# The last row tile of a graph layer: seven products split off to a bank of their own, and the steps behind them taken in two column halves

## What was changed

On TensorE the convolution of tile 3 moves ahead of the attention of tile 2. The attention of tile 3 is reordered: its seven f_hi by r_hi and seven f_lo by r_hi products run first and signal that the sums with the denominator are there; its seven f_hi by r_lo products run last and go to bank `att[0]`, which tile 0 has left. On VectorE the last tile gets steps of its own: after alpha a first mix over 256 columns (bank `att[3]` by alpha, plus the gated convolution), then a second mix (bank `att[0]` by alpha, plus the first) in two halves of 128 columns. The tanh on ScalarE, the residual and the statistics are taken in the same two halves, and the two sets of statistics are combined by one aggregate as before.

```diff
@@ scalar: the tail of the last block, for it in range(IT)
-                tanh_mix(NB - 1, it)
+                if it < IT - 1:
+                    tanh_mix(NB - 1, it)
+                else:
+                    for h in range(2):
+                        act.wait_ge(half_mixed, h + 1)
+                        nc.scalar.activation(th[:, it, half(h)], mix_c[:, it, half(h)], ACT.Tanh,
+                                             scale=0.5).then_inc(half_tanh, 1)
@@ vector: den, rden and alpha2 of tile_steps become alpha_of(it), which tile_steps calls first
+            def last_tile_steps():
+
+
+                it, m = IT - 1, JT - 1
+                gates_of(it)
+                alpha_of(it)
+                dve.wait_ge(mixb_done, m + 1)
+                nc.vector.scalar_tensor_tensor(out=mix_a[:, it, :], in0=att[it][:, 0:D], scalar=alpha2[:, it:it + 1],
+                                               in1=mix_b[:, it, :], op0=ALU.mult, op1=ALU.add).then_inc(mixa_last, 1)
+                tile_norm_bias(it - 1)
+                dve.wait_ge(mixa_last, 1)
+                dve.wait_ge(low_high_done, 1)
+                for h in range(2):
+                    nc.vector.scalar_tensor_tensor(out=mix_c[:, it, half(h)], in0=att[0][:, half(h)],
+                                                   scalar=alpha2[:, it:it + 1], in1=mix_a[:, it, half(h)],
+                                                   op0=ALU.mult, op1=ALU.add).then_inc(half_mixed, 1)
+                for h in range(2):
+                    dve.wait_ge(half_tanh, h + 1)
+                    nc.vector.scalar_tensor_tensor(out=res[:, it, half(h)], in0=th[:, it, half(h)], scalar=0.5,
+                                                   in1=x_r[:, m, half(h)], op0=ALU.mult,
+                                                   op1=ALU.add).then_inc(half_res, 1)
+                    dve.wait_ge(half_res, h + 1)
+                    nc.vector.bn_stats(stats_last[:, h, :], res[:, it, half(h)]).then_inc(half_stats, 1)
+                dve.wait_ge(half_stats, 2)
+                mv_set = mark(nc.vector.bn_aggr(mv[:, it, :], stats_last[:]))
+                dve.wait_ge(dve_step, mv_set)
+                nc.vector.tensor_scalar(var_eps[:, it:it + 1], mv[:, it, 1:2], EPS_VAR, None,
+                                        ALU.add).then_inc(var_set, 1)
+
-            for it in range(IT):
-                if it == IT - 1:
-                    gates_of(it)
+            for it in range(IT - 1):
                 tile_steps(it)
+            last_tile_steps()
             normalise_last()
@@ tensor: the tail of the last block
             tail_adj(0)
-            for it in range(IT):
-                if it + 1 < IT - 1:
-                    tail_adj(it + 1)
-                if it == IT - 1:
-                    tail_adj(it)
+            for it in range(IT - 1):
+                tail_adj(it + 1)
                 for jt in range(JT - TAIL, JT):
...
+
+            it = IT - 1
+            for jt in range(JT - TAIL, JT):
+                nc.tensor.matmul(att[it][:, 0:HC], f_hi[:, jt % ST, it * P:(it + 1) * P], r_hi[:, jt, 0:HC],
+                                 start=False, stop=False, skip_group_check=True)
+                low_part(last, jt, it)
+            pe.wait_ge(mixc_done, last * IT + 1)
+            for jt in range(JT - TAIL, JT):
+                ins = nc.tensor.matmul(att[0][:, 0:D], f_hi[:, jt % ST, it * P:(it + 1) * P], r_lo[:, jt, 0:D],
+                                       start=(jt == JT - TAIL), stop=(jt == JT - 1), skip_group_check=True)
+            ins.then_inc(low_high_done, 1)
```

More of the change, by code:

```diff
@@ L144, in graph_layer @@
         stats = sb("stats", [P, IT, 6], F32)
+        stats_last = sb("stats_last", [P, 2, 6], F32)
         mean2 = sb("mean2", [P, IT], F32)
@@ L227, in graph_layer @@
         last_out = sem("last_out")
+        mixa_last = sem("mixa_last")
+        low_high_done = sem("low_high_done")
+        half_mixed = sem("half_mixed")
+        half_tanh = sem("half_tanh")
+        half_res = sem("half_res")
+        half_stats = sem("half_stats")
         stored = sem("stored")
@@ L261, in halves, with half @@
             return r[:, t, 0:2 * G0].rearrange("p (h d) -> p h d", h=2)[:, :, 0:D]
+        def half(h):
+            return slice(h * (D // 2), (h + 1) * (D // 2))
         def wait_sums(eng, b, it):
@@ L776, in gates_of, with alpha_of @@
                                         ALU.add).then_inc(gate_set, 1)
-            def tile_steps(it):
+            def alpha_of(it):
                 m, one = (NB - 1) * IT + it, slice(it, it + 1)
@@ L792, in tile_steps @@
                 dve.wait_ge(dve_step, alpha_set)
+            def tile_steps(it):
+                m, one = (NB - 1) * IT + it, slice(it, it + 1)
+                alpha_of(it)
                 mix_att(NB - 1, it, att[it][:, 0:D])
```

## What the kernel has to compute

```python
type_sum = adj @ x                                    # the same for both gates, as adj_a = adj_b = adj
attn_a = sigmoid(concat([type_sum, x], 1) @ Wa.T + ba)
attn_b = sigmoid(concat([type_sum, x], 1) @ Wb.T + bb)
h = x @ W_sa
scores = (h @ a_sa[0, :256])[:, None] + (h @ a_sa[0, 256:])[None, :]
e = where(adj != 0, exp(-leaky_relu(scores, 0.01)), 0.0)
x_a = (e / (sum(e, axis=1, keepdims=True) + 1e-5)) @ h
x_b = adj @ (x @ W_gcnb) + b_gcnb
y = x + sigmoid(attn_a * x_a + attn_b * x_b)
out = layernorm(y, axis=-1, eps=1e-5)                 # no weights
```

## Where the time went without the edit

| quantity | value |
|---|---|
| time, median of 3 runs | 182.41 us (182.26 to 183.12) |
| the profiled execution: its own time | 182.42 us |
| the profiled execution: span in the trace | 180.3 us |
| TensorE busy | 172.0 us, 95% of the span |
| VectorE busy | 144.5 us, 80% |
| ScalarE busy | 118.2 us, 66% |
| GpSimd busy | 19.1 us, 11% |
| granted TensorE clock, mean | 0.992 of full speed |

### One profiled run, no edit

One profiled execution on the slowest core, in us unless ns is written; L12 is line 12 of the kernel. 1 busy time (PEld: TensorE's weight loads), 2 busy tenths in 40 slices (PEclk: granted clock), 3 DMA queues, 4 the chain that ended last, 5 costly groups with the idle time before them and its releaser, 6 DMA issues.

```text
span 180.3 us, 4067 instructions
## 1 busy us (share of the span) xinstructions
PE 172.0 (95%) x1474; PEld 139.7 (77%) x1474; DVE 144.5 (80%) x307; ACT 118.2 (66%) x205; POOL 19.1 (11%) x32
## 2 busy tenths in 40 slices
PE   7999999999999999999999999999999999999950
PEld 2545564788888888888888888888888888888840
DVE  1799999599996743979978769799593979999783
ACT  2268737599955629489359793990996859727340
POOL 0041200212211200000130000004000000040111
PEclk9999999999999999999999999999999999999996
DMA  5969960699999986600003000000200000003001
GB/s 145 395 161 177 154 123 2 230 174 213 214 212 217 212 170 200 269 0 2 4 0 120 0 0 0 0 0 0 106 10 0 0 4 2 0 0 122 28 30 58
DMA packets 5646, 16.92 MB, mean 94 GB/s; under 512 B 1264, under 2 KB 2048, under 8 KB 5504
## 3 DMA queue, kind: packets, MB, share of 16 engines
q0 software_dynamic: 2304, 8.39, 24.5%
q1 hardware_dynamic: 3328, 8.34, 12.9%
HBM read 23.01 MB, written 2.11 MB: 139 GB/s over the span
## 4 chain that ended last, share of the span: by engine, by line
PE 89%; DVE 5%; issue 2%; ACT 2%; POOL 1%; POOLq 0%; DVEq 0%
PE gcn L928 15%; PE gcn L930 15%; PE att L944 15%; PE att L938 15%; PE att L940 15%; PE att L865 6%; PE gcn L865 3%; PE gcn L832 3%; ACT w_hi L383 1%; DVE x_parts L528 1%; DVE peaks_x L539 1%; ACT x_parts L378 1%; DVE x_t L697 1%; DVE stats L708 0%; DVE x_parts L704 0%
## 5 line engine op out<-in xcount | busy, mean ns | idle before, releaser
L938 PE MATMUL att<-r_hi,f_hi 128*128 128x257 f16 x256 | 61.6, 273 | 0.0
L940 PE MATMUL att<-r_lo,f_hi 128*128 128x256 f16 x256 | 61.5, 272 | 0.0
L928 PE MATMUL gcn<-r_hi,adj 128*128 128x258 f16 x256 | 60.0, 273 | 0.0
L930 PE MATMUL gcn<-r_lo,adj 128*128 128x258 f16 x256 | 59.8, 272 | 0.0
L502 DVE SCALAR_TENSOR_TENSOR f<-f,cap,adj 128x512 f32<-128x512 f32 x64 | 45.1, 747 | 18.2 <-ACT f L354 16.4
L944 PE MATMUL att<-r_hi,f_lo 128*128 128x257 f16 x256 | 44.9, 273 | 0.0
L354 ACT ACTIVATE f<-sl_wide,expo_b 128x512 f32<-128x512 f32 (+1 forms) x64 | 42.5, 714 | 1.1 <-DMA sl_wide<-sl_dram 1.1
L511 DVE TENSOR_TENSOR f_lo<-f,f_hi 128x1024 f16<-128x1024 f32 x32 | 39.0, 1221 | 3.2 <-ACT f_hi L361 2.5
L361 ACT CAST f_hi<-f 128x1024 f16<-128x1024 f32 x32 | 33.1, 1035 | 9.9 <-PE att L944 5.5
L944 PEld LDWEIGHTS att<-r_hi,f_lo 128*128 128x128 f16 x256 | 24.9, 97 | 3.5 <-DVE f_lo L511 0.3
L930 PEld LDWEIGHTS gcn<-r_lo,adj 128*128 128x128 f16 (+1 forms) x256 | 25.0, 98 | 3.3
(11 more groups left out here) (117 smaller groups left out, 143.3 us busy)
## 6 DMA issues: line engine op xcount, KB each, us to landing
adj<-in_adjT POOLq DMA_DIRECT2D x16, 512.0 KB, 6.9
x_r<-in_xrows SPq DMA_DIRECT2D x1, 2048.0 KB, 7.8
out_dram<-x_r SPq DMA_DIRECT2D x3, 512.0 KB, 2.7
x_t<-in_xT SPq DMA_DIRECT2D x2, 512.0 KB, 6.3
sl_wide<-sl_dram SPq DMA_DIRECT2D x1, 768.0 KB, 5.1
x_t<-in_xT SPq DMA_DIRECT2D x1, 640.0 KB, 7.8
w_f<-in_w SPq DMA_DIRECT2D x1, 512.0 KB, 4.9
out_dram<-x_r SPq DMA_DIRECT2D x4, 128.0 KB, 1.8
```

What stands on the lines that cost most here:

```text
L928: nc.tensor.matmul(gcn[it][:, 0:GC], a, r_hi[:, jt, G0:RC], start=(jt == 0), stop=False, skip_group_check=True)
L930: return nc.tensor.matmul(gcn[it][:, 0:GC], a, r_lo[:, jt, G0:RC], start=False, stop=(jt == JT - 1), skip_group_check=True)
L938: nc.tensor.matmul(att[it][:, 0:HC], f, r_hi[:, jt, 0:HC], start=(jt == 0), stop=False, skip_group_check=True)
L940: nc.tensor.matmul(att[it][:, 0:D], f, r_lo[:, jt, 0:D], start=False, stop=False, skip_group_check=True)
```

## On the chip

Run time went up by 0.66%.

The changed kernel takes 183.69 us (median of 6 runs, 183.65 to 184.09) against 182.35 us for the kernel before; the ratio is 1.0066 with a 95% interval of 1.0044 to 1.0088, so it is slower. By the ratio that is about 1.2 us; the medians differ by 1.34. The profiled execution has a span of 181.6 us, before 180.3 us.

The account below looks back on a forecast made before the run. The prediction took TensorE to set the pace until about 173.9 us, with VectorE's own order, without slack, deciding the end. 0.84 for tile 2 plus 0.54 for the last tile, about 1.4 us, gave 183.8 us, range 183.2 to 184.3.

Parts of the forecast that it names:

- The delay of tile 2: VectorE, tile 2: convolution moved ahead ends its sums at about 171.65 us, so its denominator starts 0.84 us later.
- the step: VectorE, tile 2 to last denominator: 3.14 us without slack, so the last denominator moves to about 174.83 us.
- The last tile: VectorE, mix to aggregate: first mix 0.55, half mix 0.32, half tanh 0.44, four operations of 0.30; 2.51 us, 0.54 more.
- The sum: Last tile, mix to aggregate: first mix plus half mix, half tanh, residual and statistics of both halves, together 2.51 us.
- The way to the other side: Tile 2's delay absorbed, first mix done beside the last products, halves overlapping better: 182.6 us; chances faster 0.04, within 0.5% 0.13.
- the end, taken to be unchanged: After the last tile's aggregate: power, normalisation and store follow as before, with nothing added.

## Looking back

### Why the prediction was right

The kernel became slower because of two additions to the path through VectorE: the convolution of tile 3, placed ahead of tile 2's attention products, keeps VectorE waiting for tile 2 (0.83 us), and the last tile's extra mix stands in full on that path, as TensorE had been done for 1.6 us by then (some 0.5 us, of which the halves gave 0.06 back, so 0.45 from mix to aggregate). Measured were 183.69 us against 182.35 (ratio 1.0066, interval 1.0044 to 1.0088); forecast were 183.8 us, in a range of 183.2 to 184.3.

- **VectorE, not TensorE, is the limit in the tail.** The prediction read this from the last denominator, which started at 173.99 us just when both the products and tile 2's VectorE work were done. A coincidence of two ends can be read either way, so the test was to take one away: without the last tile's seven f_hi by r_lo products TensorE ended 0.77 us earlier, and the kernel took 0.9999 (0.9986 to 1.0012) of its time before. The prediction also said that TensorE sets the pace until about 173.9 us, and that is too late: in the chain of the kernel before the path left TensorE at tile 1's denominator, at 167.84 us. TensorE was busy for 95% of the span, and a shorter TensorE was worth nothing at this place. The Trainium skill ("Trainium Kernel Development and Optimization", section Performance Expectations) calls matmul busy time a bad metric for the distance to the roofline, since matmuls are pipelined. Here the share doesn't show the limit at the end either: 95% over the whole span says nothing on the last 6.3 us, from 173.95 to 180.3, in which TensorE has no work.
- **The delay of tile 2.** Forecast was a denominator 0.84 us later, since the convolution takes longer than tile 2's sums had lain ready. Measured from tile 1's last VectorE operation, the distance grew from 0.07 to 0.90 us, by 0.83. With the convolution put back and the rest of the change kept the kernel took 182.85 us; with that move alone in the kernel before it took 183.20, against 182.37 before. The convolution's 14 matmuls take 1.55 us, so some 0.7 us of them fell into a time in which VectorE was not ready for tile 2 anyway. By that, an estimate, about six of the 14, at 0.11 us each, could have gone ahead for nothing.
- **What the step got wrong in size.** It carried the 0.84 in full to the last denominator, reading the 3.14 us between the two denominators as VectorE work with no slack. Some 0.06 of it was a wait for TensorE: without the seven products the distance was 3.08 (170.71 to 173.79). After the change it is 3.08 too (171.59 to 174.67), so the last denominator came 0.77 us later and not 0.84, counted from tile 1's last VectorE operation. Of those 0.06 us 0.04 were lost again on the way to the last tile's mix, which came 0.81 us later (4.78 us behind tile 1 instead of 3.97).
- **The last tile.** Forecast were 2.51 us from mix to aggregate, 0.54 more than before; measured were 2.42, 0.45 more. Each term was a little too large: 0.52 instead of 0.55 from first to second mix, 0.72 instead of 0.32 + 0.44 = 0.76 from there to the first residual, 1.18 instead of 4 x 0.30 = 1.20 from there to the aggregate.
- **The halves.** The sum implied that they save about as much as they cost. With the second mix, tanh, residual and statistics at full width, and the rest of the change kept, the kernel took 183.64 us, not to be told from the changed kernel's 183.69; in the traces 1.90 us in halves stand against 1.96 at full width. In halves the first residual starts 0.72 us after the second mix instead of 1.04, since the tanh of the first half runs on ScalarE while VectorE still mixes the second. The residual and the statistics, in four operations instead of two, then take 1.18 us instead of 0.92. So 0.32 us are saved and 0.26 spent. What a split costs is to be seen in the durations, of the source lines of the half mix and of the half residual after the change (minimum, median and maximum in ns):

```profile
L840 DVE SCALAR_TENSOR_TENSOR x_t<-att,alpha,x_t x2: 341/346/351, 176.0 to 176.3; 128x128 f32<-128x128 f32 x2
```

```profile
L845 DVE SCALAR_TENSOR_TENSOR x_parts<-x_t,x_r x2: 275/284/293, 176.7 to 177.3; 128x128 f32<-128x128 f32 x2
```

  Two half mixes last 2 x 0.346 = 0.69 us against 0.48 for the whole one, two half residuals 2 x 0.284 = 0.57 against 0.43: each split adds 0.21 us of duration where an operand lies in PSUM and 0.14 where all lie in SBUF. Part of it can overlap with the next operation: the two half mixes took 0.61 us from the start of the first to the end of the second. The Trainium skill ("Perfetto Trace Analysis", section Optimizing Scalar/DVE Operations) gives a data-access overhead of every VectorE instruction, about 60 ns on SBUF and 125 ns on PSUM, and says that the profiled latency shows about twice as much. By these figures a split would add, as an estimate, 0.12 and 0.25 us; the measured 0.14 and 0.21 agree in size and order.
- **The way to the other side** that was named didn't happen. Of a first mix done beside the last products nothing came: TensorE ended at 173.86 us, the first mix started at 175.47. It would need VectorE to reach the last tile before TensorE finishes it. The delay of tile 2 was not absorbed (0.81 of 0.83 us reached the last mix), and the halves gave 0.06 us.

By the distances the whole is 1.29 us where the prediction summed up 1.38: the delay reached the last mix with 0.81 instead of 0.84, the last tile grew by 0.45 instead of 0.54, and the end, taken to be unchanged, by 0.03. By the ratios the two parts on their own, +0.44 us with the convolution put back and +0.82 us with that move alone, add up to 1.26 us against about 1.2 for the whole; each of the three has an interval of 0.3 to 0.4 us to either side, so nothing of size is left to explain.

### What to carry to other kernels

Before work is moved from the end of one engine to run beside another, see whether the other engine is free then: where it arrives at the end just as late by its own queue, the room to gain is nothing, which leaving the work out altogether shows in one run. And when the order of a shared engine is changed for the sake of the last tile, look at the tile that is now served later, and at how long its sums lay ready before: what goes beyond that time is a delay, and an engine that takes its tiles in program order carries it to the end, as VectorE did here with 0.81 us. Splitting a chain of operations into halves pays only as far as the overlap with another engine exceeds the fixed part of every extra instruction.

### What the runs showed that was not expected

Leaving out the seven products let the last denominator start 0.06 us sooner behind tile 2's gate (0.07 instead of 0.13 us), yet only 0.03 us of it reached the mix: from tile 2's `var_eps` to the last mix it took 0.93 instead of 0.96 us. In all five runs and traces beside the kernel before this distance is 0.93 to 0.94 us, whatever TensorE does. A second chain lies just below the first there: gate on VectorE, gated convolution on ScalarE (0.51 us), mix, which waits for it in the program. The gated convolution of the last tile, in the kernel before and without the seven products:

```profile
174.11 0.51 ACT L434 ACTIVATE x_t<-x_t,gate 128x256 f32<-128x256 f32 x1 [0.99 <-DVE gate L775]
```

```profile
173.97 0.51 ACT L434 ACTIVATE x_t<-x_t,gate 128x256 f32<-128x256 f32 x1 [0.99 <-DVE gate L775]
```

It ended at 174.62 and 174.48, and the mix started at 174.75 and 174.58, so 0.13 us behind it before and 0.10 us without the seven products; in the other traces it is 0.10 us too. That this chain takes over at that point is read from these distances and from the order of the operations; it wasn't tried by itself.
